# Output projection in token order, three tiles inside the last head pair, x tile 0 quantized between residuals

## The diff under test

Output tiles run in the order 0 to 15. Tiles 0 to 2 are cut into pieces between steps 18 to 38 of the last pair, all in one bank pair (PS[3]); tiles 3 to 15 follow the attention. Their normalizers' broadcast gets a buffer of its own (`rbl`) of full length. The residual stream has seven x buffers, and all loads of it move to the sync queue. On VectorE each residual is followed by one part of a weight job; tile 0 is subtracted, quantized and transposed between residuals, tile 1 after them. LN2's mean and variance are formed once for tiles 1 to 15 (the variance for all 16), with one square root. The first gate matmul waits for weight jobs 61 and 62 only, the fourth chunk of tile 0 for the last ones; the down weights' loads are split 2, 3, 3 blocks. Buffers move to make room (left out below).

```diff
-ORDER = list(range(4, NT)) + list(range(4))
-NXC = 6
-OBANK = [i % 4 for i in range(13)] + [2, 1, 2]
+NXC = 7
+
+XP = [i % NXC for i in range(NT - 2)] + [2, 0]
+XP_N = [16 * sum(1 for j in range(i + 1) if XP[j] == XP[i])
+        for i in range(NT)]
+
+
+def prior(i):
+
+    return max(j for j in range(i) if XP[j] == XP[i])
+
+
+OBANK = [3] * 3 + [i % 4 for i in range(3, NT)]
+
+EARLY = 3
+OUT_PIECES = {18: (0, 0, 4), 19: (0, 4, 8), 20: (0, 8, 11), 21: (0, 11, 14),
+              22: (0, 14, 16), 23: (0, 16, 18), 26: (1, 0, 4),
+              27: (1, 4, 8), 28: (1, 8, 12), 29: (1, 12, 16),
+              30: (1, 16, 18), 33: (2, 0, 4), 34: (2, 4, 8), 35: (2, 8, 12),
+              36: (2, 12, 14), 37: (2, 14, 16), 38: (2, 16, 18)}
...
-            gather(4 * NP - 1)
+            p, w0, b = NP - 1, W_OUTP - W_PAIR, 4 * NP - 4
+            load_wo(0)
+            load_wo(1)
+            gather(b - 1)
+            w_slot(w0)
+            gather(b)
+            scatter(p - 1)
+            load_wo(2)
+            load_wo(3)
+            spread(p - 1, 2 * p - 2)
+            block_scatter(0)
+            w_slot(w0 + 1)
+            spread(p - 1, 2 * p - 1)
+            block_spread(0)
+            load_xt(0)
+            load_xt(1)
+            gather(b + 1)
+            w_slot(w0 + 2)
+            block_scatter(1)
+            load_xt(2)
+            block_spread(1)
+            load_xt(3)
+            w_slot(w0 + 3)
+            load_xt(4)
+            gather(b + 2)
+            w_slot(w0 + 4)
             block_scatter(2)
             block_spread(2)
-            load_xt(3)
+            w_slot(w0 + 5)
+            w_slot(w0 + 6)
+
+
+            gather(b + 3)
+            load_xt(5)
+            load_xt(6)
             w_slot(W_OUTP)
-            for b in range(4 * NP - 3, 4 * NP):
-                sp.wait_ge(l_den[b % 3], 64 * (b // 3 + 1))
-            load_xt(4)
-            load_xt(5)
+            block_scatter(3)
+            load_xt(7)
+            block_spread(3)
+            load_xt(8)
+            load_xt(9)
+            w_slot(W_OUTP + 1)
+            load_xt(10)
             sp.wait_ge(pe_block, 4 * NP)
             for k in range(2):
                 sp.wait_ge(l_wst[k], st_n(66 + k))
...
                 out=wuT.ap()[:, 0:6, :, :],
                 in_=wuT_d[:, 0:6144].rearrange("p (n c f) -> p n c f", c=KC,
                                                f=128)).then_inc(l_wu, 16)
-            block_scatter(3)
-            block_spread(3)
-            for i in range(W_OUTP + 1, NW):
-                w_slot(i)
+            load_xt(11)
+            load_xt(12)
+            w_slot(W_OUTP + 2)
+            load_xt(13)
+            load_xt(14)
+            load_xt(15)
+            x_transpose(0)
+            load_xf(1)
+            w_slot(W_OUTP + 3)
+            load_xf(3)
+            sp.wait_ge(l_xT[0], 16)
             sp.dma_start(
                 out=wgT.ap()[:, 16:NJ, :, :],
                 in_=wgT_d[:, 16384:NJ * 1024].rearrange(
                     "p (n c f) -> p n c f", c=KC, f=128)
             ).then_inc(l_wg, 16)
-            sp.wait_ge(dve_mult, N_MULT + 4)
-            sp.wait_ge(act_sq, 12)
-            for i in (10, 11):
-                sp.wait_ge(l_x1[i % NXC], 32)
-            for n, (d0, d1) in enumerate(((0, 2), (2, 6), (6, 8))):
+            w_slot(W_OUTP + 4)
+            load_xf(2)
+            load_xf(0)
+            w_slot(W_OUTP + 5)
+            for n, (d0, d1) in enumerate(((0, 2), (2, 5), (5, 8))):
+                if n == 0:
+                    for i in (11, 12, 13):
+                        sp.wait_ge(l_x1[XP[i]], XP_N[i])
                 if n == 1:
...
+                    w_slot(W_OUTP + 6)
+                    w_slot(W_OUTP + 7)
                     for k in range(2):
                         sp.wait_ge(l_wt[k], wt_n(NW - 2 + k))
-                if n == 2:
-                    sp.wait_ge(pe_o, NT)
-                    x_transpose(0)
-                    sp.wait_ge(act_sq, NT)
-                    x_transpose(1)
-                    sp.wait_ge(l_xT[0], 16)
                 sp.dma_start(out=wdT.ap()[:, d0:d1, :, :],
                              in_=wd_v[:, d0:d1, :, :]).then_inc(l_wd[n], 16)
+            x_transpose(1)
...
-            def out_proj(i):
-                t, ps = ORDER[i], PS[OBANK[i]].ap()
-                if i == 0:
-                    te.wait_ge(l_wo, 64)
-                if i in (0, 4, 8):
-                    te.wait_ge(dve_mult, N_MULT + t // 4 + 1)
-                if i == 0:
-                    te.wait_ge(act_exp, NS * NP)
-                elif i == 2:
-                    te.wait_ge(act_den, 4 * NP)
-                elif i >= 4:
-                    te.wait_ge(dve_x1, max(j for j in range(i)
-                                           if OBANK[j] == OBANK[i]) + 1)
-                for nh in range(2):
+            def out_mm(i, first, end):
+
+                ps = PS[OBANK[i]].ap()
+                if first == 0:
+                    if i == 0:
+                        te.wait_ge(l_wo, 64)
+                        te.wait_ge(act_unit, LAST_QK + 1)
+                    if i % 4 == 0:
+                        te.wait_ge(dve_mult, N_MULT + i // 4 + 1)
+                    if i == 4:
+                        te.wait_ge(act_exp, NS * NP)
+                    elif i == 6:
+                        te.wait_ge(act_den, 4 * NP)
+                    elif 0 < i <= 3:
+                        te.wait_ge(dve_x1, i)
+                    elif i >= 7:
+                        te.wait_ge(dve_x1, i - 3)
+                for m in range(first, end):
+                    nh, pr = divmod(m, NP + 1)
                     o = ps[:, nh * 512:(nh + 1) * 512]
-                    for pr in range(NP):
-                        te.matmul(o, attnT[:, pr, t * 128:(t + 1) * 128],
+                    if pr < NP:
+                        te.matmul(o, attnT[:, pr, i * 128:(i + 1) * 128],
                                   wo.ap()[:, pr, nh * 512:(nh + 1) * 512],
                                   start=(pr == 0), stop=False)
-                    mm = te.matmul(o, ones1.ap(),
-                                   bos.ap()[:, nh * 512:(nh + 1) * 512],
-                                   start=False, stop=True)
-                mm.then_inc(pe_o, 1)
+                    else:
+                        mm = te.matmul(o, ones1.ap(),
+                                       bos.ap()[:, nh * 512:(nh + 1) * 512],
+                                       start=False, stop=True)
+                if end == 2 * NP + 2:
+                    mm.then_inc(pe_o, 1)
 
...
                     if t == 0 and ci == 0:
+                        for j in (61, 62):
+                            te.wait_ge(l_wt[j % 2], wt_n(j))
+                    if t == 0 and ci == 3:
                         for j in range(2):
                             te.wait_ge(l_wt[j], wt_n(NW - 2 + j))
-                    if t == 0 and ci == 4:
                         te.wait_ge(l_wg, 16)
...
+                if p == NP - 1 and s in (28, 36):
+                    stat_sum((28, 36).index(s))
+                if p == NP - 1 and s in (29, 37):
+                    stat_sq((29, 37).index(s))
+
...
+            w_abs_(W_OUTP + 1)
+            c.wait_ge(dve_neg2, 1)
             sub_mean(0)
-            stat_sq(12)
-            x_abs_(0)
-            stat_sum(13)
-            stat_sq(13)
-            c.wait_ge(dve_neg2, 7)
-            sub_mean(1)
-            for i in (14, 15):
+            for i in range(2, NT):
                 stat_sum(i)
                 stat_sq(i)
-            rstd(6, ORDER[10], ORDER[10] + 2)
-            rstd(7, ORDER[12], ORDER[12] + 4)
+                if i % 3 == 0:
+                    w_abs_(W_OUTP + 1 + i // 3)
+                if i == 6:
+                    x_abs_(0)
+            c.wait_ge(dve_neg2, 2)
+            sub_mean(1)
+            c.wait_ge(dve_ri2, 1)
+            c.activation(rstd2[:], ri2[:], AFT.Sqrt).then_inc(act_rstd2, 1)
             c.activation(sum2[:, 0:1], ri2[:, 0:1], AFT.Silu)
+            w_abs_(NW - 1)
+
...
+            def ln2_mean(t0, t1):
+                v.wait_ge(act_sum, t1)
+                v.tensor_scalar(negm2[:, t0:t1], sum2[:, t0:t1], -1.0 / D,
+                                None, Alu.mult).then_inc(dve_neg2, 1)
+
+            def ln2_var():
+                v.wait_ge(act_sq, NT)
+                v.tensor_scalar(ex2[:], sq2[:], 1.0 / D, 1e-5, Alu.mult,
+                                Alu.add)
+                v.wait_ge(dve_neg2, 2)
+                v.tensor_tensor(mm2[:], negm2[:], negm2[:], Alu.mult
+                                ).then_inc(dve_mom2, 1)
+                v.wait_ge(dve_mom2, 1)
+                v.tensor_tensor(va2[:], ex2[:], mm2[:], Alu.subtract
+                                ).then_inc(dve_var2, 1)
+                v.wait_ge(dve_var2, 1)
+                v.reciprocal(ri2[:], va2[:]).then_inc(dve_ri2, 1)
...
+            p, w0 = NP - 1, W_OUTP - W_PAIR
```

(179 more changed lines are left out.)

174 lines of the change are left out of this document (59 added, 115 removed).

## The program it belongs to

```python
x = x + attn(layernorm(x))         # causal softmax attention, RoPE, output projection Wo
x = x + ffn(layernorm(x))          # second layernorm: LN2 below
# ffn: fp4_linear(silu(fp4_linear(h, w_gate)) * fp4_linear(h, w_up), w_down)
# fp4_linear(x, w): quantize-dequantize x and w in blocks of 16, then x @ w.T
```

## Where the time went without the edit

| | |
|---|---|
| median of three runs | 1158.82 us (1158.7 to 1161.92) |
| profiled execution: its own time, its span | 1156.92 us, 1155.4 us |
| cores' spans, mean granted clock | 1147.2 to 1155.4 us, 0.958 to 0.967 |
| busy in the span: TensorE, VectorE, ScalarE, GpSimd | 1043.4, 978.6, 694.4, 145.4 us |
| 590 to 680 us: TensorE, VectorE, ScalarE busy | 63.6, 64.3, 44.5 us of 90 |
| 590 to 680 us: granted clock by thirds | 0.89, 0.89, 0.74 |

### Its profile

One profiled execution on the slowest core, in us unless ns is written; L12 is line 12 of the kernel. 1 busy time (PEld: TensorE's weight loads), 2 busy tenths in 40 slices (PEclk: granted clock), 3 DMA queues, 4 the chain that ended last, 5 costly groups with the idle time before them and its releaser, 6 DMA issues.

```text
span 1155.4 us, 17351 instructions; the slowest of 8 cores (1147.2 to 1155.4 us)
## 1 busy us (share of the span) xinstructions
PE 1043.4 (90%) x5640; PEld 417.2 (36%) x5640; DVE 978.6 (85%) x966; ACT 694.4 (60%) x920; POOL 145.4 (13%) x138
## 2 busy tenths in 40 slices
PE   1899999999999898987697579899999999999996
PEld 0343333333333232322132134444444444444442
DVE  4598987778898999998677668999999999999974
ACT  3678878787878888888344455444444444444430
POOL 1101111111121111111101001111111111111110
PEclk9999999999999999978598879999999999999998
DMA  9977776766867695658699960133323333333312
GB/s 211 257 157 162 175 157 149 150 143 156 183 165 178 141 179 127 148 133 198 142 292 211 230 208 13 37 75 77 87 72 73 74 72 70 72 81 74 67 45 61
DMA packets 185624, 153.14 MB, mean 133 GB/s; under 512 B 152896, under 2 KB 156992, under 8 KB 184896
## 3 DMA queue, kind: packets, MB, share of 16 engines
q1 hardware_dynamic: 178464, 132.11, 48.5%
q0 software_dynamic: 3904, 8.39, 4.5%
q10 hardware_dynamic: 3168, 11.54, 3.5%
HBM read 94.98 MB, written 25.82 MB: 105 GB/s over the span
## 4 chain that ended last, share of the span: by engine, by line
PE 69%; DVE 8%; issue 7%; DMA 7%; ACT 5%; SPq 3%; POOL 1%; ACTq 0%; DVEq 0%; POOLq 0%
PE ps L828 13%; PE ps L839 12%; PE ps L857 12%; PE ps L718 9%; PE ps L738 6%; PE ps L771 6%; PE ps L707 4%; PE ps L755 3%; ACT PT L940 2%; PE ps L745 2%; DMA qx<-wd 2%; DMA x_a<-x 1%; DMA rb<-rscr 1%; DVE qx L1146 1%; DVE qx L1138 1%
## 5 line engine op out<-in xcount | busy, mean ns | idle before, releaser
L940 ACT ACTIVATE PT<-ps 128x1024 bf16<-128x1024 f32 (+1 forms) x320 | 280.1, 910 | 46.1 <-PE ps L745 29.4
L828 PE MATMUL ps<-wgT,xqT 128*128 128x512 bf16 (+1 forms) x768 | 170.9, 366 | 9.0 <-DMA xqT<-xqb 8.3
L839 PE MATMUL ps<-wuT,xqT 128*128 128x512 bf16 (+1 forms) x768 | 167.9, 361 | 0.0
L857 PE MATMUL ps<-wdT,hqT 128*128 128x512 bf16 x704 | 160.2, 384 | 6.5 <-DMA hqT<-hqb 6.5
L738 PE MATMUL ps<-qk 64*128 64x512 bf16 (+3 forms) x640 | 118.3, 364 | 34.1 <-ACT PT L940 32.2
L1519 POOL TENSOR_SCALAR qs_bmc<-qs_bm 128x64 f32<-128x64 f32 (+1 forms) x68 | 78.4, 1152 | 538.1 <-DVE qs_bm L1125 531.7
L718 PE MATMUL ps<-xlT,wqk 128*128 128x512 bf16 x512 | 144.7, 383 | 1.4 <-ACT vat L925 1.4
L1016 ACT ACTIVATE h_u<-ps,rstd 128x512 f32<-128x512 f32 (+1 forms) x96 | 62.3, 649 | 105.7 <-PE ps L828 105.7
L771 PE MATMUL ps<-PT,vat 128*64 128x512 bf16 (+3 forms) x640 | 124.0, 385 | 1.0 <-ACT vat L950 0.8
L1020 ACT ACTIVATE h_y<-ps,rstd 128x512 f32<-128x512 f32 (+1 forms) x96 | 62.5, 651 | 79.3 <-PE ps L839 79.3
L828 PEld LDWEIGHTS ps<-wgT,xqT 128*128 128x128 bf16 x768 | 75.6, 99 | 91.4 <-issue 13.5
(11 more groups left out here) (89 smaller groups left out, 1289.5 us busy)
## 6 DMA issues: line engine op xcount, KB each, us to landing
qx<-wu SPq DMA_DIRECT2D x22, 512.0 KB, 4.3
qx<-wg SPq DMA_DIRECT2D x22, 512.0 KB, 4.3
x_a<-x SPq DMA_DIRECT2D x16, 512.0 KB, 15.1
qx<-wd SPq DMA_DIRECT2D x16, 512.0 KB, 4.6
out<-x_t SPq DMA_DIRECT2D x16, 512.0 KB, 2.8
sw<-qk SPq DMA_DIRECT2D x56, 128.0 KB, 2.4
rb<-rscr SPq DMA_DIRECT2D x28, 256.0 KB, 4.4
xscr<-x_t ACTq DMA_DIRECT2D x12, 512.0 KB, 6.9
```

The source lines that it names most:

```text
L828: mm = te.matmul(g_bank[k][:, 0:cn], xqT[t % 2].ap()[:, kc, :], wgT.ap()[:, n0:n1, kc, :], start=(kc == 0), stop=(kc == KC - 1))
L839: mm = te.matmul(u_bank[k][:, 0:cn], xqT[t % 2].ap()[:, kc, :], wuT.ap()[:, n0:n1, kc, :], start=(kc == 0), stop=(kc == KC - 1))
L857: mm = te.matmul(psO[t % 2][:, nh * 512:(nh + 1) * 512], hqT[q % NH].ap()[:, jj, :], wdT.ap()[:, 4 * nh:4 * nh + 4, j, :], start=(j == 0), ...
L940: c.activation(PT[n % NPT].ap()[:, :, o:512], PS[n % 2].ap().rearrange("p (h f) -> p h f", h=2)[:, :, o:512], AFT.Exp, bias=-12.0, scale=0.125
```

## A guess before measuring

VectorE's order was taken to set the pace behind attention. The fourth gate chunk 39 us sooner, about 7 given back and a feed-forward layer that only shifts gave 1127 us, range 1111 to 1144.

## Timing with the edit

Faster: a run takes 1.6% less time than it did.

The kernel took 1142.53 us (median of four runs, 1141.52 to 1143.09) against 1159.92 before on the same chip: ratio 0.984, 95% interval 0.981 to 0.987. The forecast was 1127, so the time fell by 17.4 us where 32 were expected. Ratios and means here leave out executions in which the cores of one die ran at a lower clock.

What follows compares the result with a forecast made beforehand.

Steps and rivals of the forecast that it cites:

- The fourth gate chunk would start at 85 us after attention instead of 124.: Stage behind attention: with gates waiting for the last weights, the fourth gate chunk starts 39 us sooner.
- The sum: Attention's end to fourth gate chunk: 62 us to the last residual, 20 of VectorE work, about 3 for a transpose.
- The 17 operations of the sum: VectorE behind the last residual: nine weight parts, LN2, most of tile 1's quantization, 1.2 us each, 20 us.
- the 62 us: Stage behind attention: last residual about 62 us after attention, with 13 tiles (58 us) remaining and repeated small waits removed.
- The change puts three tiles into the last pair, where TensorE has gaps: Last attention pair: three output tiles fit TensorE's gaps, leaving 13 tiles, 58 us, behind attention.
- It ends slower if tile 0's piece at step 18 stalls TensorE.: Last pair: a normalizer as late as 556.6 ends the 22 later steps about 15 us later; 1167 us, slower 0.05.
- 556.6: Time at which the first block's normalizer came on VectorE before the change; the slower case assumes it again.
- the 15 us that the rival needed: Slower case: an estimated 15 us for x loads that wait for a free buffer, part of its 40 us.
- the rival: Slower case: tile 0's piece stalls TensorE, tiles 1 and 2 and x loads add time; 1167 us, slower 0.05.
- the row that it named: Exponentials' row of the profile before, cited for at least 1.02 us for each of the 22 later steps.
- I give back about 7: Estimated loss: tile 1's transpose queues behind over 4 MB of down weights; last pair's VectorE work grows by two residuals.

## Looking back

### Why the prediction was right in direction and half in size

The main cause of the gain: tile 0's quantization and transpose, and the first three gate chunks (groups of eight gate matmuls) that hang on it, now run beside the last weight jobs (the quantization of the weights) instead of behind them. The last weight itself left VectorE no sooner, 89.2 us after attention instead of 86.6 (means of the cores); but the first gate chunk now starts 24.6 us ahead of it instead of 25.8 behind it, and the fourth 3.5 us behind it instead of 37. With tile 0's quantization put back behind the weights the cores' mean span rose from 1135.1 to 1147.6 us, 12.5 of the 17.7 that the change gave. The split wait is what lets the chunks use it: with one wait for all weights, and the early quantization kept, the span was 1142.9.

*"The fourth gate chunk would start at 85 us after attention instead of 124."* The mechanism held: 92.7 instead of 123.8 (means of the cores), 31 of 39 us. The sum was 62 us to the last residual, 20 of VectorE's work to the last weight and 3 for a transpose; over the cores these took 63.9, 25.3 and 3.5. So 5.3 of the 7.7 us that were missed lie between the last residual and the last weight. The 17 operations of the sum are there; on the slowest core (25.2 us) VectorE also waited 3.5 us, 2.5 of them for a weight's transpose, and the rest is reciprocals and LN2's small operations, which the sum left out.

The sum also left out that the change adds 4 MB of stores and reloads to a stage in which the DMA engines' share is near one. Cutting these 4 MB to an eighth brought the fourth chunk to 86.4, mostly by a last residual that came 5.0 us sooner. So the 62 us were near the mark, but not for the work alone: in them VectorE sat 9.9 us (10.97 on the slowest core) waiting for the normalizer of the last block of 512 tokens. Taking this wait away alone, by a later place for that normalizer, brought only 1.7 us: waits for x loads took its place. The Trainium skill says, in "DMA: Bandwidth & Descriptors" (Issuing engines are not separate DMA queues), that transfers started by different engines run on the same 16 DMA engines and interleave; the runs agree, as cutting stores that ScalarE issues, and a few reloads, brought the fourth chunk, which waits for the sync queue's weight transposes, forward by 6.3 us, but they do not show that no other way leads there.

*"The change puts three tiles into the last pair, where TensorE has gaps"*, and the pair grows by two residuals only. This is the step that failed. The pair grew by 14.4 us, more than the 13 us of matmuls that left the stage at 4.3 us a tile. TensorE did have gaps: behind step 20 of the pair's 40 the pieces cost 3.6 us on core 0. But its steps wait for exponentials, these stand on ScalarE behind the weight jobs' absolute values, and these wait for VectorE's weight products. The normalizers, placed early to feed the tiles, stand ahead of those products, with their waits for broadcasts: the product of weight job 60, the last that exponentials of the pair stand behind, ended 54.7 us into the pair instead of 43.7. Of these 11.0 us VectorE idled 7.6 (12.1 instead of 4.5); the rest is work that now stands ahead.

With no early tile in the pair, and the same order of normalizers on VectorE, the product still ended at 53.2 and the pair took 62.9 us, 8.9 more than before; so 8.9 of the 14.4 us come from the order and 5.5 with the tiles. With the seventh pair's normalizers left out the product ended at 49.1 and the pair fell from 68.4 to 63.5 with all three tiles in it. Placing the normalizers and the pieces later did not help (pair 70.1, one execution): TensorE then waited 7.2 us at the first piece for its normalizer. So the early tiles bought nearly nothing: with all 16 behind attention the mean span was 1137.2, 2 us more. In the stage behind attention they took off 6.4 us and not 13, since VectorE waits as long there with them (15.5 us, 9.9 of it for the last block's normalizer) as without them (15.7 us, 12.3 of it for TensorE).

*"It ends slower if tile 0's piece at step 18 stalls TensorE."* Half of this came: steps 16 to 20 took 16.1 us instead of 4.0. But the piece's own wait was 2.63 us on core 0, with the normalizer at 537, not 556.6; the exponentials' wait was the larger (4.51 us), and the x loads did not add the 15 us that the rival needed. The rival priced each later step at 1.02 us or more; that is one full-width exponential, and the row that it named gives 0.91 us as the mean over all widths.

*"I give back about 7"* put tile 1's transpose among the losses. It does come 6.1 us late, but 3.9 of that return in the rest of the layer, which before had a wait of nearly 3 us at tile 2. With the transpose ahead of the down weights the kernel's ratio to before was 0.986 (0.984 to 0.989), no better than the changed kernel's 0.984, and its mean span 1133.2, 2 us less.

The measured time lies 1.5 us inside the upper end of the range, 1144, and that is in part luck. The chunk gave 31.1 us, the pair took 14.4 and tile 1 6.1; that leaves 10.6. Another 6.0 us, the 3.9 behind tile 1 and 2.1 by which the last pair started earlier, were not in the forecast, and without them the time would have been above the range.

LN2's operations once and the dropped waits for sums were not tried alone. With tile 0 behind the weights the fourth chunk still came 16 us sooner after attention than before, about what the pair's growth takes. By the traces 5.3 of these 16 us are a last weight that came sooner (81.3 us after attention instead of 86.6), and 11 lie between the last weight and the first gate chunk (14.8 us instead of 25.8), where the kernel before waited for sums. How much each change has in them stays open.

### What to carry to other kernels

Before work is moved into the idle time of one engine, follow the chain that feeds that engine: here TensorE's gaps were waits for ScalarE, which waited for VectorE, and what was added to VectorE ahead of the products that ScalarE needs lengthened the pair nearly one for one (without the tiles 9.5 us at the product, 8.9 at the pair's end). A sum of operations leaves out what the DMA engines cost; here their share was near one, 4 MB of added stores and reloads cost 6 us, and a wait that was taken away came back elsewhere. A chain that ends a stage is worth moving beside the work in front of it, if the waits behind it are split so that its result can be used.

### What the runs showed of the hardware

On core 0 a DMA transpose of one 128 x 1024 weight tile took 1.25 us to issue late in the last pair and 9.98 us in the stage behind it, where the DMA share was 1.11, and everything behind it on the sync queue came after it; a 128 KB broadcast of a block's normalizers landed after 3.0 to 7.1 us. The Trainium skill gives, in "DMA: Bandwidth & Descriptors" (Specifications), about 358 GB/s of HBM bandwidth for a core; no window of 30 us passed that here. A share of 0.95 to 1.13 went with 257 to 326 GB/s over the cores of the changed kernel between 590 and 650 us, and with up to 332 when the added traffic was cut, so by that figure alone the engines would not have looked full.
